# Attention scores as three 64-row products on two row groups

**Profiler page.** The page is one execution under the profiler, slowest core; times in us unless marked ns, Lnnn a source line. Parts: engine busy times, 40 slices in busy tenths (PEclk is TensorE's granted clock), DMA queues, the critical chain, the costliest instruction groups (busy, mean ns, idle before and its releaser), DMA issues. The chain is left out here.

```text
span 2843.8 us, 49715 instructions
## 1 busy us (share of the span) xinstructions
PE 2507.9 (88%) x15554; PEld 2210.0 (78%) x15554; DVE 2084.1 (73%) x3899; ACT 1790.9 (63%) x3191; POOL 525.3 (18%) x549
## 2 busy tenths in 40 slices
PE   3799999999999999999999999999679840889997
PEld 2689889988988988998898899889557630667776
DVE  5589789969978986996897799689578867642222
ACT  3578768868877885886788688678545531111110
POOL 0012202212220220221121022112112202240110
PEclk9899999999999999999999999999889975899999
DMA  8421202022131102212212120221144322130000
GB/s 319 150 75 24 80 25 84 17 91 80 21 96 63 33 18 84 82 22 94 69 28 67 35 83 21 92 75 25 46 163 164 135 116 70 39 90 1 30 30 15
DMA packets 113449, 202.69 MB, mean 71 GB/s; under 512 B 30320, under 2 KB 42128, under 8 KB 109968
## 3 DMA queue, kind: packets, MB, share of 16 engines
q1 hardware_dynamic: 99408, 163.52, 18.0%
q0 software_dynamic: 8960, 21.02, 2.7%
q10 hardware_dynamic: 4800, 14.68, 1.3%
HBM read 154.96 MB, written 44.22 MB: 70 GB/s over the span
## 5 line engine op out<-in xcount | busy, mean ns | idle before, releaser
L590 DVE TENSOR_TENSOR b_ptlo<-b_ps,b_pthi 128x512 fp32r<-128x512 f32 x1024 | 660.5, 685 | 74.9 <-ACT b_pthi L521 69.8
L521 ACT ACTIVATE b_pthi<-b_ps 128x512 fp32r<-128x512 f32 x1024 | 595.1, 597 | 136.9 <-PE b_ps L689 106.4
L689 PE MATMUL b_ps<-ident,b_probs 128*128 128x128 f32 x4096 | 592.5, 273 | 5.3 <-DVE b_ptlo L590 3.3
L704 PE MATMUL b_ps<-b_pthi,b_vs 128*128 128x256 f32 x2048 | 587.2, 312 | 7.3 <-DVE b_ptlo L590 7.3
L510 ACT ACTIVATE b_probs<-b_probs,b_lowest 128x1024 f32<-128x1024 f32 x512 | 585.2, 1143 | 12.3 <-DVE b_lowest L577 12.3
L704 PE MATMUL b_ps<-b_ptlo,b_vs 128*128 128x256 f32 x2048 | 521.1, 280 | 0.0
L689 PEld LDWEIGHTS b_ps<-ident,b_probs 128*128 128x128 f32 x4096 | 474.4, 140 | 43.2 <-DVE b_ptlo L590 6.7
L704 PEld LDWEIGHTS b_ps<-b_pthi,b_vs 128*128 128x128 f32 x2048 | 386.1, 189 | 17.1 <-DVE b_ptlo L590 10.6
L704 PEld LDWEIGHTS b_ps<-b_ptlo,b_vs 128*128 128x128 f32 x2048 | 388.2, 190 | 5.2
L577 DVE CUSTOM_DVE_ANT_0 b_probs<-b_ps,b_mask_add,b_lowest 128x1024 f32<-128x1024 f32 x256 | 327.6, 1280 | 43.8 <-DVE b_lowest L577 41.5
L669 PE MATMUL b_ps<-b_ks,b_qhi 128*128 128x512 f32 x1024 | 329.7, 403 | 8.7 <-DVE b_lowest L577 8.7
(11 more groups left out here) (178 smaller groups left out, 3699.0 us busy)
## 6 DMA issues: line engine op xcount, KB each, us to landing
raw<-ctxT SPq DMA_DIRECT2D x18, 1024.0 KB, 5.9
b_mask_in<-mask SPq DMA_DIRECT2D x64, 256.0 KB, 4.0
b_raw<-ctxT SPq DMA_DIRECT2D x16, 1024.0 KB, 7.0
w_hi_heads<-w_split SPq DMA_DIRECT2D x8, 1536.0 KB, 9.5
w_lo_heads<-w_split SPq DMA_DIRECT2D x8, 1536.0 KB, 12.9
c_o_raw<-attT SPq DMA_DIRECT2D x10, 1024.0 KB, 7.9
a_xin<-x SPq DMA_DIRECT2D x8, 1024.0 KB, 6.7
xnT<-a_xt ACTq DMA_DIRECT2D x8, 1024.0 KB, 4.2
```

What stands on the lines that cost most here:

```text
L521: act.activation(pthi[:, g % RING, :], ps[:, TB + g % TBANKS, :], ACT.Copy).then_inc(pt_hi, 1)
L590: dve.tensor_tensor(ptlo[:, g % RING, :], ps[:, TB + g % TBANKS, :], f32(pthi[:, g % RING, :]), ALU.subtract).then_inc(pt_lo, 1)
L689: last = pe.transpose(ps[:, TB + g % TBANKS, m * NB + nt * P:m * NB + (nt + 1) * P], probs[:, j % 2 * NT + nt, col:col + P], ident[:, :])
L704: last = pe.matmul(ps[:, OB, 0:NB], vs[:, 2 * d + m, j % HALF, :], pt[:, v % RING, m * NB:(m + 1) * NB], start=(d == 0 and m == 0 and pt i ...
```

**Starting point.**

| | before |
|---|---|
| median time | 2842.28 us |
| the profiled execution's own time | 2845.4 us |
| its span in the profile | 2843.8 us |
| TensorE, matmuls | 2507.9 us busy (88%) |
| TensorE, weight loads | 2210.0 us busy (78%) |
| VectorE | 2084.1 us busy (73%) |
| ScalarE | 1790.9 us busy (63%) |
| mean granted clock of TensorE | 0.947 |

**Reference program.**

```python
# B, N, M, D = 4, 1024, 2048, 512; 8 heads of 64
xn = layernorm(x)
q = (xn @ Wq).reshape(B, N, H, D).transpose(0, 2, 1, 3)
kv = (context @ Wkv).reshape(B, M, 2, H, D).transpose(2, 0, 3, 1, 4)
k, v = (kv[0], kv[1])
attn = einsum('bhnd,bhmd->bhnm', q, k) * 64 ** -0.5
attn = softmax(where(mask, attn, -inf), axis=-1)
x = x + einsum('bhnm,bhmd->bhnd', attn, v).transpose(0, 2, 1, 3).reshape(B, N, C) @ Wo
x = x + light_ffn(layernorm(x)) + heavy_ffn(layernorm(x), 512 chosen tokens)
```

**Change tried.**

`ks` is laid out anew: the first half of a head's keys (chunks 0 and 1) lies in partitions 0 to 63, the second half in 64 to 127, with high and low parts side by side in the free dimension. A score now takes 512 keys of each half, one PSUM bank for each, and makes three products for each bank, high by high, high by low, and low by high, each over 64 rows; the product of the two low parts is no longer computed. The matmuls of the two banks alternate, and work on the two halves of the partitions. The mask is read and the probabilities are written in the new order of the keys, and `weigh` picks the rows of `vs` that belong to it.

```diff
--- before.py
+++ after.py
@@ -244,6 +244,11 @@
 RAW_SLOT = (0, 0, 1, 2, 0, 1)
 
 
+def key_tile(n):
+
+    return n // 4 % 2 * 8 + n // 8 * 4 + n % 4
+
+
 def tiles_to(c):
 
     return sum(4 if of_context else 2 for of_context, _ in ORDER[:c])
@@ -265,7 +270,7 @@
         def sem(name):
             return ctx.enter_context(nc.semaphore("b_" + name))
 
-        ks = sb("b_ks", [P, HALF, M], F32R)
+        ks = sb("b_ks", [P, 2, HALF, M // 2], F32R)
         vs = sb("b_vs", [P, M // P, HALF, P], F32R)
         qhi = sb("b_qhi", [P, HALF, N], F32R)
         qlo = sb("b_qlo", [P, HALF, N], F32R)
@@ -320,6 +325,11 @@
 
         QK = 4 * BLOCKS
 
+        def keys_of(chunk, part, h):
+
+            group, col = chunk // 2 * HD, chunk % 2 * CH
+            return ks[group:group + HD, part, h, col:col + CH]
+
         def chunk_hi(act, it, c, pieces):
 
             for n in pieces:
@@ -359,7 +369,7 @@
                                                   bank[a * HD:(a + 1) * HD, :], ACT.Copy)
                 elif n < 2:
                     for a in range(2):
-                        last = act.activation(ks[0:HD, 2 * n + a, col:col + CH],
+                        last = act.activation(keys_of(ORDER[c][1], 0, 2 * n + a),
                                               bank[a * HD:(a + 1) * HD, :], ACT.Copy)
                 else:
                     t = col // P + 2 * (n - 2)
@@ -381,8 +391,8 @@
                                                      f32(qhi[0:HD, 2 * n + a, cols]), ALU.subtract)
                 elif n < 2:
                     for a in range(2):
-                        last = dve.tensor_tensor(ks[HD:P, 2 * n + a, cols], bank[a * HD:(a + 1) * HD, :],
-                                                 f32(ks[0:HD, 2 * n + a, cols]), ALU.subtract)
+                        last = dve.tensor_tensor(keys_of(ORDER[c][1], 1, 2 * n + a), bank[a * HD:(a + 1) * HD, :],
+                                                 f32(keys_of(ORDER[c][1], 0, 2 * n + a)), ALU.subtract)
                 else:
                     t = col // P + 2 * (n - 2)
                     last = dve.tensor_tensor(vs[:, t:t + 2, :, HD:P],
@@ -575,9 +585,10 @@
                     dve.wait_ge(maxed, 2 + it * QK + 4 * j + k)
                 wait_alone(dve, passed, scored, it * QK + 4 * j + k + 1)
                 dve.tensor_tensor_reduce(
-                    out=probs[:, s, c * 1024:(c + 1) * 1024],
-                    in0=ps[:, SB + 2 * (k % 2):SB + 2 * (k % 2) + 2, :].rearrange("p a n -> p (a n)"),
-                    in1=mask_add[:, nb % 2 * NT + nt, c * 1024:(c + 1) * 1024], scale=-SCALE,
+                    out=probs[:, s, c * 1024:(c + 1) * 1024].rearrange("p (a n) -> p a n", a=2),
+                    in0=ps[:, SB + 2 * (k % 2):SB + 2 * (k % 2) + 2, :],
+                    in1=mask_add[:, nb % 2 * NT + nt, :].rearrange("p (a c n) -> p c a n", a=2, c=2)[:, c],
+                    scale=-SCALE,
                     scalar=BIG if c == 0 else lowest[:, s, 0:1], op0=ALU.add, op1=ALU.min,
                     accum_out=lowest[:, s, c:c + 1]).then_inc(maxed, 1)
 
@@ -663,11 +674,11 @@
 
                 pe.wait_ge(maxed, it * QK + 4 * j + k + 1)
                 row = nb * NB + nt * P
-                for q in (qhi, qlo):
+                for n, (q, part) in enumerate(((qhi, 0), (qhi, 1), (qlo, 0))):
                     for m in range(2):
-                        col = (2 * c + m) * CH
-                        last = pe.matmul(ps[:, SB + 2 * (k % 2) + m, :], q[:, h, row:row + P],
-                                         ks[:, h, col:col + CH], start=q is qhi, stop=q is qlo,
+                        group = slice(m * HD, (m + 1) * HD)
+                        last = pe.matmul(ps[:, SB + 2 * (k % 2) + m, :], q[group, h, row:row + P],
+                                         keys_of(2 * m + c, part, h), start=n == 0, stop=n == 2,
                                          skip_group_check=True)
                 last.then_inc(scored, 1)
 
@@ -701,7 +712,7 @@
                     pe.wait_ge(o_copied, it * BLOCKS + j + 1)
                 for m in range(2):
                     for pt in (pthi, ptlo):
-                        last = pe.matmul(ps[:, OB, 0:NB], vs[:, 2 * d + m, j % HALF, :],
+                        last = pe.matmul(ps[:, OB, 0:NB], vs[:, key_tile(2 * d + m), j % HALF, :],
                                          pt[:, v % RING, m * NB:(m + 1) * NB],
                                          start=(d == 0 and m == 0 and pt is pthi),
                                          stop=(d == STEPS - 1 and m == 1 and pt is ptlo),
```

**After the run.** Slower: a run takes 0.95% more time than it did.

| | after |
|---|---|
| median time | 2870.36 us (2868.6 to 2871.8, 4 runs) |
| against before | ratio 1.0095, 95% interval 1.0077 to 1.0112 |
| span in the profile | 2868.3 us |
| TensorE, matmuls | 2530.3 us busy (88%) |
| TensorE, weight loads | 2113.2 us busy (74%) |

The account below looks back on a forecast made before the run. TensorE was taken to bound the attention until VectorE takes over: 0.91 us saved of a 10.93 us block, limited by VectorE's 10.25 to an expected 10.5, so 0.4 us a block, some 52 us: 2790 us, between 2735 and 2860.

Parts of the forecast that it names:

- TensorE sets the pace of a block: Attention stage: TensorE, 99.6% busy, passes a block in 10.93 us; time taken off it moves the end until VectorE takes over.
- the products on two row groups run side by side: Attention scores: matmuls on different row groups were assumed to overlap, so six cost three times 0.227 us, 0.68 us a score.
- a score falls from 0.91 to 0.68 us and a block by 0.91 us: Attention scores on TensorE: 0.23 us saved a score, 0.91 us a block of four, 116 us over 128 blocks.
- side case: Milder rival: TensorE empties before and after each of three score stretches in a block, about 2845 us; no difference had 0.09.
- six tails of 0.16 us: Time lost as TensorE empties around a block's three score stretches: 0.96 us a block, eating the gain, about 2845 us.
- The floor that VectorE was to set: Attention block: VectorE's 9.9 us of work plus 0.3 us of waiting, so no block below about 10.25 us.

**Why the prediction was wrong.**

The main cause of the measured outcome, 2870.36 us instead of 2842.22: TensorE pays for every passage between matmuls of 128 rows and of 64, about 0.19 us, and the change makes six passages in each block of the attention (one head, 256 queries), in and out of three stretches of scores (scores next to each other). Side by side, the scores should have saved 0.91 us a block, but the block grew from 10.93 to 11.16 us, 29 us on 128 blocks. With the four matmuls of every score cut to 64 rows on one row group (one half of the 128 rows), nothing overlapping and nothing added, the kernel took 3009.78 us instead of 2844.10 in the same session. Most full blocks took 12.08 us instead of 10.93: 1.15 us for six passages, 0.19 each, 147 of the 166 us. Most of the rest is TensorE waiting for VectorE, 17.1 us against 3.3. With the same order of work in both kernels, the gain or loss goes with the number of passages in a block:

| order of a block | passages | 128-row scores | 64-row scores | difference |
|---|---|---|---|---|
| scores in two stretches | 4 | 2902.14 us | 2889.53 us | -12.6 us |
| as in the diff, three | 6 | 2842.22 us | 2870.36 us | +28.1 us |
| four | 8 | 2857.47 us | 2909.45 us | +52.0 us |

The kernel before took 2842.22 to 2845.02 us in the three sessions from which these rows come. From four passages to eight the difference moves by 64.6 us, 0.13 us for each of 4 x 128 passages (0.16 in the first step, 0.09 in the second). That is less than the 0.19 us of the block sums. Part of the reason is that an order costs something by itself: with two stretches TensorE waits for VectorE about once a block in both kernels, and with four the 128-row kernel too needs 0.54 us instead of 0.46 for the first score matmuls behind the added transposes. What else lowers it was not found, so a passage costs 0.09 to 0.19 us, by how it is measured.

Point by point:

- That TensorE sets the pace of a block was right: after the change it was 100% busy in the stretch from 1200 to 1300 us and ScalarE's waits for its transposes grew from 106.4 to 155.3 us.
- That the products on two row groups run side by side, called an assumption, was right: four such matmuls take 0.46 us in mid-stretch, where four 128-row ones took 0.91. The Trainium skill (TensorEngine Tiling, Theoretical Speedup) allows up to 2x for 64 rows, and the trace agrees.
- That a score falls from 0.91 to 0.68 us and a block by 0.91 us was right only away from the ends of a stretch. The step that failed is the sum: it took the whole 0.91 us off TensorE's block, put nothing for the passages, and so let VectorE set the end, at 10.5 us a block and about 2790 us. The price of the passages was left to a side case that ended near no difference, for which the chance was 0.09. The side case, that TensorE loses time before and after each stretch, was the main case; the runs show this price, but not that it is TensorE emptying, as the prediction had it.
- It was also undersized: six tails of 0.16 us, 0.96 us a block, about 2845 us (0.05 us a block more than the saving, so 2849 by its own numbers). The block grew by 0.23 us instead of falling by 0.91, so six passages cost 1.14 us, 0.19 us each. The trace shows where it is lost: before, the transposes' weight load started 0.22 us ahead of its matmul, under the running scores; after, load and matmul start together.
- The Trainium skill (TensorEngine Tiling, Key Properties) says that a change of the tiling mode drains TensorE, without a price. The starts in the trace fit it: behind the change, load and matmul both start at 1227.79 us. The kernel with 64 rows on one row group shows that 64 rows alone are enough, whether or not a second group is used.
- The floor that VectorE was to set, 10.25 us a block, never came into play in the changed kernel: the block took 11.16 us.

That VectorE and ScalarE are close behind showed elsewhere: with two of the four scores of a block moved next to each other, and the transposes between them put behind, the kernel before took 2902.14 us, 58 us more, by its order alone. TensorE's weight loads for the scores then waited 128 times for VectorE to empty the banks that the scores are written to, 68.8 us in all, against 16 times and 15.6 us. So fewer passages could not be had for nothing here: with the scores joined, the 64-row kernel took 2889.53 us with the transposes behind them, 2891.69 with the transposes ahead. Whether another order keeps both the overlap and the pace was not tried.

**What to carry to other kernels.**

Two 64-row products on two row groups do share the array, but count the places where the stream goes from 128 rows to 64 and back: each cost 0.09 to 0.19 us here, up to nearly one 512-column matmul (0.23), so a stretch must save more than two of them. By the block's sum (0.19 us a passage) a stretch of one score saved 0.23 us here and paid 0.38; a stretch of two, which saves 0.45, just pays for itself. With two such stretches in a block the 64-row scores were indeed 12.6 us ahead of 128-row scores in the same order, though that order was slower than the old one for both. And test a reordering on the old kernel too: without that control, the runs with two stretches would have looked like evidence against the true cause.

**What the runs showed of the hardware.**

- Row count alone changes the cost at the edges: 64-row matmuls of 512 columns cost the same in mid-stretch as 128-row ones (about 0.23 us), but four transposes between two such scores took 0.58 us instead of 0.36, and their weight load no longer ran under the scores. In all, six changes of the row count in a block cost 1.15 us (12.08 against 10.93).
- Two row groups in turn hold the full rate of both: in mid-stretch four 64-row matmuls of 512 columns take 0.46 us from start to start (1227.01 to 1227.47), 0.115 us apiece.
